# One order table for all pairs and tiles, or own tables for the first and the last; the low half of c2 on VectorE; one wait for all weights, or separate ones

**Profiler page.** One profiled execution on the slowest core, in us unless ns is written; L12 is line 12 of the kernel. 1 busy time (PEld: TensorE's weight loads), 2 busy tenths in 40 slices (PEclk: granted clock), 3 DMA queues, 4 the chain that ended last, 5 costly groups with the idle time before them and its releaser, 6 DMA issues.

```text
span 635.2 us, 9249 instructions
## 1 busy us (share of the span) xinstructions
PE 522.8 (82%) x3092; PEld 318.3 (50%) x3092; DVE 477.3 (75%) x710; ACT 339.9 (54%) x584; POOL 217.8 (34%) x183
## 2 busy tenths in 40 slices
PE   0013534647999999999999999999999999999997
PEld 0011212324764576457644864486447644764673
...
GB/s 261 147 99 175 280 227 147 136 209 86 142 79 156 109 151 75 137 120 142 96 126 121 136 113 114 134 135 113 92 156 127 122 99 115 131 84 33 32 1 34
DMA packets 220095, 79.34 MB, mean 125 GB/s; under 512 B 205584, under 2 KB 206224, under 8 KB 220048
## 3 DMA queue, kind: packets, MB, share of 16 engines
...
## 4 chain that ended last, share of the span: by engine, by line
PE 61%; DVE 9%; POOL 4%; DMA 3%; issue 2%; DVEq 0%; POOLq 0%; SPq 0%
PE psF L993 8%; PE psF L994 7%; PE psF L995 7%; PE psF L1009 5%; PE psF L1011 4%; PE psF L1010 4%; PE psA L952 4%; PE psA L943 4%; DMA x<-yh 3%; PE psA L944 3%; POOL cs L436 3%; PE ring L927 3%; PE psM L975 3%; PE psF L990 2%; DVE ph L744 2%
## 5 line engine op out<-in xcount | busy, mean ns | idle before, releaser
L993 PE MATMUL psF<-x,w1s 128*128 128x256 f16 x448 | 122.5, 273 | 0.0
L994 PE MATMUL psF<-x,w1s 128*128 128x256 f16 x448 | 122.1, 273 | 0.0
L995 PE MATMUL psF<-x,w1s 128*128 128x256 f16 x448 | 122.1, 273 | 0.0
L460 POOL TENSOR_TENSOR rrstd<-rrstd,half 128x1 f32<-128x1 f32 x16 | 8.9, 554 | 243.8 <-DVE rrstd L776 235.8
L744 DVE SCALAR_TENSOR_TENSOR ph<-pe,ph 128x1024 f16<-128x1024 f32 x64 | 88.3, 1380 | 5.1 <-ACT ph L582 4.1
L571 ACT ACTIVATE pe<-ring,nmax 128x512 f32<-128x512 f32 x128 | 86.3, 679 | 5.6 <-DVE nmax L734 5.2
L1009 PE MATMUL psF<-w2h,hh 128*128 128x512 f16 x224 | 85.8, 383 | 0.0
L1010 PE MATMUL psF<-w2h,hl 128*128 128x512 f16 x224 | 84.9, 379 | 0.0
L1011 PE MATMUL psF<-w2l,hh 128*128 128x512 f16 x224 | 84.9, 379 | 0.0
L734 DVE TENSOR_REDUCE nmax<-ring 128x2 f32<-128x1024 f32 x64 | 78.0, 1218 | 4.2 <-PE ring L927 3.8
L927 PE MATMUL ring<-ks,qs 128*128 128x512 f32 x128 | 49.9, 472 | 28.8 <-ACT pe L571 19.9
(11 more groups left out here) (115 smaller groups left out, 977.7 us busy)
## 6 DMA issues: line engine op xcount, KB each, us to landing
...
pt<-ph SPq DMA_TRANSPOSE x128, 3.3
...
```

Of the source, the lines that this page charges most:

```text
L993: mm(o, w1s[:, 0, c, cols], xh, start=False, stop=False)
L994: mm(o, w1s[:, 1, c, cols], xh, start=False, stop=False)
L995: last = mm(o, w1s[:, 0, c, cols], xl, start=False, stop=(c == NC - 1))
```

**Old kernel.**

| | before |
|---|---|
| median of 3 runs | 637.6 us (637.56 to 638.53) |
| profiled execution | 637.15 us |
| its span | 635.2 us |
| mean granted TensorE clock (1 is full) | 0.957 |
| busy over the span: TensorE, VectorE, ScalarE, GpSimd | 522.8, 477.3, 339.9, 217.8 us |
| TensorE busy, 0 to 140 us | 44.6 us |
| TensorE busy, 140 us to the end | 478.2 us |
| VectorE busy, 0 to 140 us | 108.7 us |
| GpSimd's two subtractions for c2's low half (line 475) | 3.95 us each, the first from 32.3 us, the second from 40.7 us |

**Reference program.**

```python
# x, ctx: (32, 64, 512); Wq, Wk: (32, 64); Wv: (64, 64); c1_w: (16, 512); c2_w: (1792, 16); w1, w2t: (1792, 512)
def xattn(Q, K, V, ...):
    q, k, v = (einsum('oc,bcn->bon', W, .) + b for Q, K, V)
    attention = softmax(einsum('bcn,bcm->bnm', q, k), axis=-1)
    return gamma * einsum('bcm,bnm->bcn', v, attention) + V

def ffn(x, c1_w, c2_w, w1, w2t):
    inter = xf @ c1_w.T @ c2_w.T                  # (2048, 1792)
    idx = argmax of each block of 32 columns      # 56 of 1792 per token
    h = relu(einsum('bkm,bm->bk', w1[idx], xf))
    return einsum('bk,bkm->bm', h, w2t[idx])

x = x + tanh(g_xattn[0]) * xattn(layernorm(x), ctx, ctx, ...)
x = x + tanh(g_ffn[0]) * ffn(layernorm(x), c1_w, c2_w, w1, w2t)
```

**Modification.** Pairs 0, 1 and 15 and tiles 0 and 7 have tables of their own, and the tables of the other pairs, of the other tiles and of the weights have new numbers. The two subtractions `c2_low` run on VectorE in place of GpSimd. The step `all_made`, in which TensorE waited for c1, wv's halves, the tie matrix and c2, and ScalarE for all but c2, is gone; TensorE now waits for c2's low half ahead of the first `mask`, and `rank(0)` waits for c1 as it did. The tables are cut to their first lines here.

```diff
@@ -42,90 +42,192 @@
-PAIR_ITEMS = [(-29.9, "load"), (-22.7, "ctx_high"), (-15.5, "ctx_low"), (-13, "power"), (-10, "stats"),
-              (-8.1, "stats_sum"), (-7.8, "z_ctx"), (-6.9, "xn_low"), (-5.1, "xn"), (-2.9, "z_add"),
-              (-2.8, "xn_high"), (-1.1, "proj_q"), (0.4, "proj_k"), (1, "q_high"), (1.6, "k_high"), (2.2, "q_low"),
-              (2.9, "k_low"), (3.6, "proj_v"), (3.8, "energy", 0), (5.2, "turn_high", 0), (5.3, "v_scale"),
-              (5.5, "energy_max", 0), (5.9, "v_low"), (6.1, "energy", 1), (10.1, "v_high"),
-              (10.9, "energy_exp", 0), (11.2, "energy_max", 1), (11.3, "turn_v"), (11.4, "p_high", 0),
...
-PAIR_AT = [30.4, 58.3, 85.7, 113.5, 141.4, 168.7, 196.6, 224, 252.1, 279.5, 307.3, 334.7, 362.7, 390.6, 418.1,
-           445.9]
...
-TILE_AT = [125.5, 180.7, 236.1, 291.7, 346.9, 403, 458.3, 522.6]
...
-WEIGHT_ITEMS = [(-35.4, "load_weights", 6), (-28.5, "turn_w1", 0), (-23.7, "more_casts"), (-11.9, "w1_high", 0),
-                (-11.3, "turn_w1", 1), (-0.8, "w1_scale", 0), (0.3, "load_weights", 7), (1, "w1_high", 1),
-                (5.6, "w1_low", 0), (5.9, "w1_low", 1), (6.6, "load_weights", 8), (6.8, "turn_w1", 2),
-                (7.7, "load_weights", 9), (8.1, "w1_scale", 2), (9.2, "c2_high"), (10.5, "w1_scale", 4),
-                (10.6, "w1_high", 2), (11.1, "w1_low", 2), (11.1, "turn_w1", 3), (11.8, "w1_low", 3),
-                (12.2, "c1_turn"), (13.6, "w1_high", 3), (13.9, "w1_high", 4), (14.8, "turn_w1", 4),
-                (15.8, "load_weights", 10), (16.4, "w1_scale", 6), (18.3, "w1_low", 4), (18.3, "turn_w1", 5),
...
+PAIR_FIRST = [(-124.65, "ctx_high"), (-113.37, "ctx_low"), (-89.54, "stats"), (-87.78, "proj_k"),
+              (-64.69, "stats_sum"), (-64.22, "power"), (-61.72, "xn"), (-57.53, "xn_high"), (-51.2, "load"),
+              (-27.55, "k_high"), (-16.53, "xn_low"), (-10.86, "z_ctx"), (-2.17, "z_add"), (-1.55, "proj_q"),
+              (0.32, "q_high"), (5.26, "q_low"), (8.09, "proj_v"), (9.38, "v_scale"), (10.82, "k_low"),
+              (11.81, "v_high"), (11.86, "energy", 0), (13, "v_low"), (16.43, "energy_max", 0),
+              (16.48, "energy", 1), (16.7, "energy_max", 1), (16.93, "energy_exp", 0), (19.2, "energy", 2),
+              (19.21, "p_high", 0), (19.87, "turn_v"), (20.09, "turn_high", 0), (20.96, "energy_max", 2),
+              (23.03, "energy_exp", 1), (24.51, "p_low", 0), (26.43, "energy", 3), (28.17, "energy_max", 3),
+              (28.4, "energy_exp", 2), (28.5, "p_high", 1), (30.25, "turn_low", 0), (30.64, "p_low", 1),
+              (32.72, "turn_high", 1), (32.77, "energy_exp", 3), (32.82, "p_high", 2), (34.93, "turn_low", 1),
...
+PAIR_SECOND = [(-32.02, "load"), (-29.71, "stats"), (-29.69, "ctx_high"), (-24.12, "ctx_low"), (-21.68, "z_ctx"),
+               (-20.64, "stats_sum"), (-19.63, "power"), (-18.36, "xn"), (-13.71, "xn_high"), (-10.11, "xn_low"),
+               (-9.85, "z_add"), (-7.4, "proj_q"), (-7.38, "proj_k"), (-1.67, "q_high"), (-1.62, "k_high"),
...
+PAIR_ITEMS = [(-25.88, "load"), (-18.15, "ctx_high"), (-17.28, "ctx_low"), (-17.11, "stats"), (-13.9, "stats_sum"),
+              (-7.98, "power"), (-6.14, "xn"), (-6.09, "xn_high"), (-3.28, "xn_low"), (-2.81, "z_ctx"),
+              (-0.29, "proj_q"), (-0.14, "z_add"), (0.25, "proj_k"), (1.66, "q_high"), (2.34, "k_high"),
+              (2.39, "q_low"), (3.94, "proj_v"), (5.11, "k_low"), (5.75, "v_scale"), (5.86, "v_high"),
...
+PAIR_LAST = [(-33.31, "load"), (-27.12, "ctx_high"), (-19.92, "stats"), (-19.84, "ctx_low"), (-19.1, "stats_sum"),
+             (-13.61, "power"), (-12.54, "xn"), (-6.1, "xn_high"), (-4.95, "xn_low"), (-4.15, "z_ctx"),
...
+PAIR_TABLES = [PAIR_FIRST] + [PAIR_SECOND] + [PAIR_ITEMS] * 13 + [PAIR_LAST]
...
+PAIR_AT = [31.39, 72.87, 104.28, 135.17, 166.3, 197.62, 229.1, 260.4, 291.27, 321.87, 353.1, 384.89, 416.35,
+        447.96, 478.34, 513.04]
...
+TILE_FIRST = [(-1.93, "up", 0, 0), (-1.63, "up", 0, 1), (0.22, "up", 1, 0), (1.46, "up", 1, 1), (3.32, "relu", 0),
+              (3.66, "up", 2, 0), (4.03, "up", 2, 1), (4.88, "h_low", 0), (5.19, "up", 3, 0), (5.33, "up", 3, 1),
...
+TILE_ITEMS = [(0.49, "up", 0, 0), (1.22, "up", 0, 1), (1.38, "up", 1, 0), (2.86, "up", 1, 1), (3.62, "relu", 0),
+              (4.97, "up", 2, 0), (5.08, "h_low", 0), (5.19, "up", 2, 1), (5.31, "up", 3, 0), (6.52, "up", 3, 1),
...
+TILE_LAST = [(-102.77, "up", 0, 0), (-101.53, "up", 0, 1), (-91.64, "up", 1, 0), (-68.89, "up", 1, 1),
+             (-46.55, "up", 2, 0), (-45.26, "relu", 0), (-38.58, "up", 2, 1), (-37.52, "h_low", 0),
...
+TILE_TABLES = [TILE_FIRST] + [TILE_ITEMS] * 6 + [TILE_LAST]
...
+TILE_AT = [145.07, 208.11, 271.25, 332.83, 395.43, 458.98, 520.82, 749.17]
...
+WEIGHT_ITEMS = [(-32.77, "c2_high"), (-31.04, "more_casts"), (-26.61, "w1_scale", 0), (-22.8, "w1_high", 0),
+                (-9.21, "w1_low", 0), (-7.56, "w1_high", 1), (-6.53, "w1_scale", 2), (-6.49, "w1_low", 1),
+                (-3.18, "load_weights", 6), (4.19, "turn_w1", 0), (4.95, "load_weights", 7), (6.2, "w1_scale", 4),
+                (9.71, "w1_high", 2), (10.27, "turn_w1", 1), (11.59, "w1_low", 2), (12.39, "load_weights", 8),
+                (13.13, "c2_low", 32), (16.68, "w1_high", 3), (16.76, "turn_w1", 2), (19.19, "w1_low", 3),
+                (21.67, "w1_scale", 6), (22.87, "load_weights", 9), (23.05, "w1_high", 4), (23.25, "w1_low", 4),
+                (23.88, "w1_scale", 8), (24.02, "turn_w1", 3), (28.98, "load_weights", 10), (30.83, "w1_high", 5),
+                (30.99, "w1_low", 5), (33.13, "c1_scale"), (34.25, "turn_w1", 4), (34.35, "turn_w1", 5),
...
-    out += [(beat + PAIR_AT[p], name, p, *part) for p in range(PAIRS) for beat, name, *part in PAIR_ITEMS]
-    out += [(beat + TILE_AT[t], name, t, *part) for t in range(TILES) for beat, name, *part in TILE_ITEMS]
+    out += [(beat + PAIR_AT[p], name, p, *part) for p in range(PAIRS) for beat, name, *part in PAIR_TABLES[p]]
+    out += [(beat + TILE_AT[t], name, t, *part) for t in range(TILES) for beat, name, *part in TILE_TABLES[t]]
@@ -468,13 +570,6 @@
                 eng.tensor_tensor(yh[:, 1, :], y[:, :], yh[:, 0, :], ALU.subtract).then_inc(s_ylo, 1)
                 eng.wait_ge(s_ylo, p + 1)
-            def c2_low(r):
-
-                eng.wait_ge(s_c2hi, 1)
-                part = slice(r, r + 32)
-                eng.tensor_tensor(c2s[part, :], c2raw[part, :], c2s[part, :].bitcast(F32), ALU.subtract).then_inc(s_c2lo, 1)
-                eng.wait_ge(s_c2lo, (32, 96).index(r) + 1)
-
             def w2_all():
                 eng.wait_ge(s_gc, 2)
@@ -491,7 +586,7 @@
                     eng.wait_ge(s_w2lp, k)
             walk({"power": power, "ctx_low": ctx_low, "xn_low": xn_low, "z_add": z_add, "res_power": res_power,
-                  "y_low": y_low, "c2_low": c2_low, "w2_all": w2_all, "w2_low": w2_low})
+                  "y_low": y_low, "w2_all": w2_all, "w2_low": w2_low})
         @block.scalar
@@ -511,9 +606,6 @@
             def c1_high():
                 eng.wait_ge(s_c1ps, 1)
                 act(c1h[:, :, :], psM[:, :].rearrange("p (c r) -> p c r", c=NC), ACT.Copy).then_inc(s_c1hi, 1)
-
-            def all_made():
-                eng.wait_ge(s_split, NSPLIT)
             def ctx_high(p):
                 j = p % 2
@@ -614,7 +706,7 @@
             walk({"setup": setup, "ctx_high": ctx_high, "xn": xn_, "xn_high": xn_high, "z_ctx": z_ctx, "q_high": q_high,
                   "k_high": k_high, "v_high": v_high, "energy_exp": energy_exp, "p_high": p_high, "y": y_,
                   "y_high": y_high, "w1_high": w1_high, "w2_high": w2_high, "c2_high": c2_high, "c1_high": c1_high,
-                  "all_made": all_made, "relu": relu})
+                  "relu": relu})
         @block.vector
@@ -676,6 +768,11 @@
                 raw = hraw[:, 5 * P:5 * P + N]
                 scale_of(s_c1s, NU, raw, 0)
                 eng.tensor_scalar(raw, raw, rscale[:, NU:NU + 1].bitcast(F32), None, ALU.mult).then_inc(s_c1pre, 1)
+
+            def c2_low(r):
+                eng.wait_ge(s_c2hi, 1)
+                part = slice(r, r + 32)
+                low(c2s[part, :], c2raw[part, :], c2s[part, :].bitcast(F32)).then_inc(s_c2lo, 1)
             def c1_low():
                 eng.wait_ge(s_c1hi, 1)
@@ -860,7 +957,7 @@
                 eng.scalar_tensor_tensor(out=res[:, k, :], in0=down_bank(t, j)[:, :], scalar=ffn_scale[:, 0:1],
                                          in1=res[:, k, :], op0=ALU.mult, op1=ALU.add).then_inc(s_done, 1)
-            walk({"setup": setup, "more_casts": more_casts, "w2_low": w2_low, "c1_scale": c1_scale, "c1_low": c1_low,
+            walk({"setup": setup, "more_casts": more_casts, "w2_low": w2_low, "c1_scale": c1_scale, "c1_low": c1_low, "c2_low": c2_low,
                   "stats": stats, "stats_sum": stats_sum, "q_low": q_low, "k_low": k_low, "v_scale": v_scale,
```

(132 more changed lines are left out.)

**Forecast.** TensorE was taken as the limit once tile work begins, VectorE as busiest in the start-up. 7 us of usable VectorE idle plus 3 us net less work start tiles about 10 us sooner: 627.5 us, range 616 to 638.

**Effect.** Faster: a run takes 3.7% less time than it did.

The kernel became faster: 613.83 us (median of 4 runs, 612.41 to 618.32) against 637.99 us, a ratio of 0.9633 with a 95% interval of 0.9583 to 0.9683. That is 24.2 us less, beyond the low end of the range that was given, 616 us.

The account below looks back on a forecast made before the run.

Parts of the forecast that it names:

- the moved subtraction: Start-up, VectorE: two small instructions slowed under GpSimd's c2 subtractions give 7.2 us back; the subtractions cost VectorE 4.5 us.
- the start-up: Before the tile work: pair 0 starts some 20 us earlier, not all kept; tile work starts about 10 us sooner.
- the two terms: VectorE in the start-up: 7 us of its idle time before 140 us counted as usable, plus net 3 us less work.
- The mechanism: TensorE's start: first matmul waits 45.11 us for c1's scaling, which pair 0's projections don't need; they now go first.
- another order of the middle pairs can give almost nothing there: Once tile work has begun: TensorE is the limit, busy 58.76 of 60 us, so reordering middle pairs gives almost nothing.
- in the tail little can be won: End of the kernel: little to gain, since the last tile still waits for the last mask; no size given.
- The feared loss: Middle: TensorE waits for picks or transposed weights, 1 us more per 16 pairs, start gives 6; near 648 us; slower 0.17.

**Why the prediction was wrong.**

The forecast was 627.5 us, 10 us faster, in a range of 616 to 638 us. It was right in direction and wrong in size: the kernel took 613.8 us, 24.2 us less than the 638.0 us of before. Below, a tile's mark is VectorE's first subtraction for its hidden values, and the lead is by how much sooner that mark comes than in the kernel before.

**Main cause.** The order of the steps, not the moved subtraction or the wait: with all order tables of before put back and only the small parts kept, the kernel took 635.1 us, so the tables are worth about 20 us. The whole change takes away 26.8 us of TensorE's idle time, not work: 14 us in the first 140 us, 12.7 us behind them. Along the tiles, the start-up gave 11.0 us of lead, the way from tile 0 to tile 6 another 7.2 us, and the step to the last tile 5.1 us.

**The start-up was foreseen nearly right.** Forecast: tile work begins about 10 us sooner, 7 us from idle time of VectorE that could be used and 3 us from less work on it. Measured: tile 0's mark comes 11.0 us sooner. Up to that mark VectorE idled 28.0 us in place of 34.1 and was busy 121.4 us in place of 126.3, so the two terms came out as 6.1 and 4.9 us. The mechanism, pair 0's projections no longer behind c1's turn (its transposition on TensorE), agrees: with c1's turn alone put first again (and ScalarE's copies of q and k a few places later) the kernel took 620.9 us, 7.1 us more. There ScalarE waited 7.3 us for the projections, and the halves of w1 waited behind it and VectorE for them. It may be a loss of ScalarE's order as well as of TensorE's; no kernel tried them apart.

**The moved subtraction was sized about right, but in the old order only.** I had counted 7.2 us for two small VectorE instructions that ran 3.70 and 4.18 us under GpSimd's c2 subtractions, less 4.5 us for doing those on VectorE. They now cost 2 x 2.02 us there, and the scaling of c1 fell from 4.18 to 0.49 us. With the old order this and the split wait brought 3.6 us, close to the 3 us net of the forecast. In the new order, putting the subtractions back on GpSimd gave 616.2 us, whose interval lies within that of the changed kernel: a tensor_scalar was stretched to 3.28 us again, and a subtraction of two SBUF tensors from 1.22 to 2.42 us, but VectorE was rid of 2 x 2.02 us, and none of it stood right ahead of the first matmul. In both traces the stretched tensor_scalar ends with GpSimd's subtraction (36.32 against 36.3 us before, 18.71 against 18.68 us in the kernel with them back), while two reductions under the other one took their usual 2.33 us. The Trainium skill, in VectorE: DVE Perf Modes, section "Two Vector instructions with no wait between them", says that VectorE's second SBUF read interface, used by instructions in a 2-port mode and by those with two SBUF tensors, is shared with GpSimd. The traces agree with it, also in that GpSimd's second subtraction took 4.86 us in place of 3.96 where one of VectorE's on two SBUF tensors was running already; no run here measured the interface by itself, and the traces don't tell in which mode the tensor_scalars ran.

**The step that failed: "another order of the middle pairs can give almost nothing there".** It rested on TensorE being busy 58.76 us of a 60 us stretch. I read 98% as full. The missing 1.24 us are three waits in every other pair, for the transposed x2 ahead of the rank product (0.6 to 1.0 us), for its split, ts (0.2 us), and for the first pick (0.2 to 0.3 us): together 0.4 to 1.5 us per tile. From tile 0's mark to tile 6's TensorE idled 6.8 us of 385.1 before and 0.05 us of 378.0 after, and that is nearly the whole of the 7.2 us that the middle gave. The products with w1 (`up`) come in half-steps, which TensorE can do while it would otherwise wait. The new order has 5 to 8 of them ahead of the rank product where 3 or 4 stood, and 2 to 4 between it and the first mask product where one stood. The counter-test: with rank, its split on VectorE and the first mask product moved earlier for six pairs, and nothing else, the kernel took 621.5 us, 7.7 us more, with the waits for x2 (4.6 us) and ts (1.1 us) back. In three of the six pairs they stood earlier than before the change, and the wait for the pick did not come back, so the near match with 7.2 us is in part chance; that the places of these steps are worth several us is shown. The sum lacked a term of 7 us.

**The end was left out of the sum too.** I wrote that in the tail little can be won, as the last tile waits for the last mask. But the last mask itself can come sooner. With the general tables for the last pair and tile the kernel took 618.0 us, 4.2 us more; TensorE waited 3.2 us for picks there, and the last tile's mark came 52.3 us after the one before it in place of 46.7 us. Start 11.0, middle 7.2, end 5.1 make 23.3 us, the whole difference of the two spans; the forecast had the first of the three. Of the 13.7 us by which it missed, the other two make 12.3 us.

**The feared loss did not come, but it is real.** The other side of the forecast was that TensorE would wait in the middle for picks or weights, at 1 us for each pair. The new tables have no such wait. Orders close to them have: with rank and the first mask product moved on TensorE alone, VectorE's order unchanged, the kernel took 638.3 us, as slow as before. VectorE still had one to three larger steps to do ahead of the split, and TensorE stood 2.1 us each time on average.

**What stays open.** With the old middle tables between the new ends the kernel took 665.1 us, 14.9 us of it in waits at the start of three tiles that neither kernel has. So the 7.2 us of the middle rest on the marks and the idle time of the two traces and on the test with rank, split and mask, not on a run with the old middle. The losses of the four kernels that each take one part back (c1's turn, the places of rank and mask, the end's tables, the subtractions) are 7.1, 7.7, 4.2 and 2.4 us, 21.4 us of the 24.2 us; the last is within the noise. The one wait for all weights was not put back in the new order, so how much of the 20 us the tables could have given with it isn't known. How much of the start-up beyond the projections comes from which step wasn't tried.
